# Another order of the engines' lists in a merged embedding and projection stage, with some rows normalised on GpSimd

## What was changed

The lists of TensorE, VectorE and ScalarE are written out in another order, with the same work on TensorE. GpSimd normalises tiles 6, 7, 10, 11, 14 and 15, which VectorE did, and ScalarE's doubling waits for them on a semaphore of their own. The statistics of a quarter's four tiles are aggregated together in `variance`. The copy of a stack to SBUF is two list entries, one for each pair of banks. The first value projection waits for seven turned pairs instead of eight; value projections stand among the units 5 to 15 and behind them, where they stood two behind each of the units 8 to 15. The cast of the masks stands ahead of the first row of VectorE. In the diff, "..." marks lines left out; the old lists stand in full above.

```diff
@@ -538,6 +538,7 @@
     rooted = k.sem("emb_rooted")
     inverted = k.sem("emb_rstd_made")
     xn_made = k.sem("emb_xn_made")
+    late_made = k.sem("emb_late_xn_made")
     doubled = k.sem("emb_doubled")
     turned = k.sem("emb_turned")
     rows_high = k.sem("emb_rows_high")
@@ -575,6 +576,11 @@
             nc.gpsimd.tensor_copy(place[:, :, :].rearrange("p x (t n) -> p (x t) n", n=DB), place_in).then_inc(place_kept, 1)
             for x in w:
                 x.split(pool)
+            for c in range(1, NQ):
+                pool.wait_ge(inverted, c + 1)
+                for t in range(TPQ * c + 2, TPQ * (c + 1)):
+                    nc.gpsimd.tensor_scalar(k.xn[:, t, 0:D], k.h[:, t, :], k.mv[:, t, 0:1], k.rstd[:, t:t + 1],
+                                            ALU.subtract, ALU.mult).then_inc(late_made, 1)
 
             pool.wait_ge(rows_made, NT)
             pool.wait_ge(masks_kept, 1)
@@ -583,14 +589,13 @@
 
         @block.tensor
         def _(te):
-            def embed_rows(first, last):
-                for t in range(first, last):
-                    te.wait_ge(onehot_made, t // TPQ + 1)
-                    if t >= 4:
-
-                        te.wait_ge(h_made, t - 3)
-                    nc.tensor.matmul(k.PS[:, B_ROWS + t % 4, 0:D], onehot[:, t * P:(t + 1) * P], table,
-                                     start=True, stop=True).then_inc(rows_made, 1)
+            def embed_rows(t):
+                te.wait_ge(onehot_made, t // TPQ + 1)
+                if t >= 4:
+
+                    te.wait_ge(h_made, t - 3)
+                nc.tensor.matmul(k.PS[:, B_ROWS + t % 4, 0:D], onehot[:, t * P:(t + 1) * P], table,
+                                 start=True, stop=True).then_inc(rows_made, 1)
 
             def turn(u):
                 te.wait_ge(doubled, u + 1)
@@ -614,9 +619,9 @@
                            k.xT, k.xl, slice(c * QW, (c + 1) * QW)).then_inc(made, 1)
 
             def project_v(t):
-                if t == 0:
+                if t < 2:
                     te.wait_ge(w[2].parts, 2)
-                    te.wait_ge(rows_low, NT // 2)
+                    te.wait_ge(rows_low, NT // 2 - 1 + t)
                 if t >= 2:
 
                     te.wait_ge(v_kept, t - 1)
@@ -655,38 +660,67 @@
                 mm.then_inc(stacked, 1)
 
             te.wait_ge(table_landed, 16 * 7)
-            embed_rows(0, 8)
...
+            for t in range(0, 10):
+                embed_rows(t)
+            for u in range(0, 2):
+                turn(u)
+            for t in range(10, 15):
+                embed_rows(t)
+            for n in range(0, 2):
+                project(n)
+            embed_rows(15)
             turn(2)
+            stack(0)
             turn(3)
-            project(1)
-            stack(0)
-            turn(4)
-            project(2)
             stack(1)
-            turn(5)
-            project(3)
+            for n in range(2, 4):
+                project(n)
+            for u in range(4, 6):
+                turn(u)
             stack(2)
-            turn(6)
             project(4)
             stack(3)
-            turn(7)
             project(5)
+            for u in range(6, 8):
+                turn(u)
             stack(4)
+            project_v(0)
             project(6)
+            project_v(1)
             stack(5)
-            for n in range(7, NU):
+            for n in range(7, 9):
                 project(n)
-                if n >= NU // 2:
-                    project_v(2 * n - NU)
-                    project_v(2 * n - NU + 1)
-                stack(n - 1)
-            stack(NU - 1)
+            project_v(2)
+            stack(6)
+            project(9)
+            project_v(3)
+            project(10)
+            stack(7)
+            for t in range(4, 6):
+                project_v(t)
+            project(11)
...
+            for t in range(11, 13):
+                project_v(t)
+            stack(14)
+            project_v(13)
+            stack(15)
+            for t in range(14, 16):
+                project_v(t)
 
         @block.vector
         def _(dve):
@@ -696,13 +730,13 @@
                 dve.wait_ge(rows_made, t + 1)
                 nc.vector.scalar_tensor_tensor(k.h[:, t, :], k.PS[:, B_ROWS + t % 4, 0:D], math.sqrt(D),
                                                pe[:, t, :], ALU.mult, ALU.add).then_inc(h_made, 1)
-                if t % TPQ:
-                    k.stat(dve, t - 1, h_made, t, before=t - 2 if t % TPQ > 1 else None)
+
+            def stat(t):
+                k.stat(dve, t, h_made, t + 1, before=None)
 
             def variance(c):
-                t = TPQ * c + TPQ - 1
-                k.stat(dve, t, h_made, t + 1, before=t - 1)
-                k.aggregate(dve, t)
+                for t in range(TPQ * c, TPQ * (c + 1)):
+                    k.aggregate(dve, t)
                 dve.wait_ge(k.mv_made, k.stat_count)
                 some = slice(TPQ * c, TPQ * (c + 1))
                 nc.vector.tensor_scalar(k.ve[:, some], k.mv[:, some, 1], 1e-5, None, ALU.add).then_inc(shifted, 1)
@@ -712,7 +746,7 @@
                 dve.wait_ge(rooted, c + 1)
                 nc.vector.reciprocal(k.rstd[:, some], k.sd[:, some]).then_inc(inverted, 1)
                 dve.wait_ge(inverted, c + 1)
-                for t in range(TPQ * c, TPQ * (c + 1)):
+                for t in range(TPQ * c, TPQ * (c + 1) - (2 if c else 0)):
                     nc.vector.tensor_scalar(k.xn[:, t, 0:D], k.h[:, t, :], k.mv[:, t, 0:1], k.rstd[:, t:t + 1],
                                             ALU.subtract, ALU.mult).then_inc(xn_made, 1)
 
@@ -732,13 +766,13 @@
                 nc.vector.tensor_tensor(parts[:, n % RING, 1, :], k.PS[:, B_QK + n % 2, :], parts[:, n % RING, 0, :].bitcast(F32),
                                         ALU.subtract).then_inc(low, 1)
 
-            def keep_stack(n):
+            def keep_stack(n, half):
 
                 m, mt, c = PROJ[n]
                 dve.wait_ge(stacked, n + 1)
-                for bank, pair in ((B_STACK, 0), (B_STACK + 2, 2)) if mt == 0 else ((B_STACK + 2, 4),):
-                    nc.vector.tensor_scalar(ks[:, pair:pair + 2, c * QW:(c + 1) * QW], k.PS[:, bank:bank + 2, :], k.cst[:, C_SHIFT:C_SHIFT + 1], None,
-                                            ALU.add).then_inc(k_kept, 1)
+                bank, pair = (B_STACK + 2 * half, 2 * half) if mt == 0 else (B_STACK + 2, 4)
+                nc.vector.tensor_scalar(ks[:, pair:pair + 2, c * QW:(c + 1) * QW], k.PS[:, bank:bank + 2, :], k.cst[:, C_SHIFT:C_SHIFT + 1], None,
+                                        ALU.add).then_inc(k_kept, 1)
 
             dve.wait_ge(landed, 16 * 2)
             for c in range(NQ):
@@ -747,51 +781,82 @@
                                         ALU.min, ALU.is_equal).then_inc(onehot_made, 1)
             for dst, c in ((k.identb, C_ID), (k.trib, C_TRI), (k.oneb, C_ONE)):
                 nc.vector.tensor_copy(dst[:, :], k.cst[:, c:c + P])
-            for t in range(4):
-                tile(t)
+            dve.wait_ge(masks_landed, 16)
+            nc.vector.tensor_copy(att["masks"][:, :, :, :], masks.rearrange("p (x h n) -> p x h n", x=3, h=2)).then_inc(masks_kept, 1)
+            tile(0)
+            stat(0)
+            tile(1)
+            stat(1)
+            tile(2)
+            stat(2)
+            tile(3)
+            stat(3)
             variance(0)
             tile(4)
-            tile(5)
+            stat(4)
             normalise(0)
-            tile(6)
+            for t in range(5, 7):
+                tile(t)
+            stat(5)
             tile(7)
+            for t in range(6, 8):
+                stat(t)
+            for t in range(8, 10):
+                tile(t)
             variance(1)
-            tile(8)
-            tile(9)
+            low_rows(0)
+            tile(10)
+            low_rows(1)
+            for t in range(11, 14):
+                tile(t)
             normalise(1)
-            low_rows(0)
-            low_rows(1)
-            tile(10)
-            tile(11)
+            tile(14)
+            stat(8)
+            low_part(0)
+            stat(9)
+            tile(15)
+            stat(10)
+            low_part(1)
+            stat(11)
             variance(2)
-            tile(12)
-            tile(13)
-            low_part(0)
+            low_rows(2)
+            stat(12)
+            low_rows(3)
             normalise(2)
-            low_rows(2)
-            low_rows(3)
-            tile(14)
-            tile(15)
+            stat(13)
+            keep_stack(1, 0)
+            keep_stack(1, 1)
+            low_part(2)
+            stat(14)
+            low_part(3)
+            low_rows(4)
+            stat(15)
+            low_rows(5)
             variance(3)
-            low_part(1)
             normalise(3)
-            low_rows(4)
...
             low_part(4)
-            keep_stack(3)
...
+            keep_stack(3, 0)
+            keep_stack(3, 1)
```

(170 more changed lines are left out.)

## What the kernel has to compute

```python
def _layernorm(x, axis=-1, eps=1e-05):
    m = jnp.mean(x, axis=axis, keepdims=True)
    v = jnp.var(x, axis=axis, keepdims=True)
    return (x - m) / jnp.sqrt(v + eps)

# _L0_tok_ref: h, 2048 x 192
emb = jnp.where((tokens < 64)[..., None], feat_emb, spec_emb)
out = emb * jnp.asarray(math.sqrt(d_model), emb.dtype) + pe[None, :, :]

# _L0_attn_ref, on the normalised rows
q = _split_heads(jnp.einsum('bsd,od->bso', x, Wq))
k = _split_heads(jnp.einsum('bsd,od->bso', x, Wk))
v = _split_heads(jnp.einsum('bsd,od->bso', x, Wv))
scores = jnp.einsum('bhid,bhjd->bhij', q, k) * norm
scores = jnp.where(causal, scores, -jnp.inf)
attn = jax.nn.softmax(scores, axis=-1)
```

## Baseline

| what | value |
|---|---|
| time, median of 3 runs | 830.48 us (828.95 to 832.25) |
| the profiled execution: its own time | 834.91 us |
| the profiled execution: span | 833.1 us |
| PE busy | 734.7 us (88%) |
| DVE busy | 565.6 us (68%) |
| ACT busy | 444.3 us (53%) |
| POOL busy | 115.1 us (14%) |
| granted clock of PE, mean | 0.929 |

### Its profile

The page is one execution under the profiler, slowest core; times in us unless marked ns, Lnnn a source line. Parts: engine busy times, 40 slices in busy tenths (PEclk is TensorE's granted clock), DMA queues, the critical chain, the costliest instruction groups (busy, mean ns, idle before and its releaser), DMA issues. The chain is left out here.

```text
span 833.1 us, 13933 instructions
## 1 busy us (share of the span) xinstructions
PE 734.7 (88%) x5168; PEld 488.9 (59%) x5168; DVE 565.6 (68%) x1283; ACT 444.3 (53%) x943; POOL 115.1 (14%) x89
## 2 busy tenths in 40 slices
PE   4789788898999999999898789999876899999992
PEld 4557533343343434343384458899535799999992
DVE  5864888797998989981086674166767666666650
ACT  1355234555777777779833359522442545555540
POOL 2000000000000000000003010000161015554562
PEclk9889569698999999999999799999996989999997
DMA  6000000000000000000011000000040134555534
GB/s 178 0 1 1 9 2 2 1 3 2 2 2 2 2 1 2 3 2 3 3 20 48 1 11 1 1 2 1 1 143 0 39 77 95 101 126 102 100 35 99
DMA packets 29141, 25.43 MB, mean 31 GB/s; under 512 B 7336, under 2 KB 26798, under 8 KB 28974
## 3 DMA queue, kind: packets, MB, share of 16 engines
q1 hardware_dynamic: 19812, 18.19, 7.8%
q0 software_dynamic: 6912, 4.72, 5.2%
q10 hardware_dynamic: 2352, 1.63, 0.7%
HBM read 18.04 MB, written 7.86 MB: 31 GB/s over the span
## 5 line engine op out<-in xcount | busy, mean ns | idle before, releaser
L1049 DVE TENSOR_REDUCE pmax<-PS 128x1 f32<-128x512 f32 (+3 forms) x432 | 252.6, 652 | 32.9 <-PE PS L975 20.1
L1088 ACT ACTIVATE probs<-PS 128x512 f32<-128x512 f32 x408 | 212.2, 610 | 99.7 <-PE PS L1009 67.2
L975 PE MATMUL PS<-ks,qs 48*128 48x512 f32 (+2 forms) x480 | 107.5, 478 | 11.9 <-DVE pmax L1049 7.4
L1035 PE MATMUL PS<-probs,v 128*32 128x512 f32 (+1 forms) x960 | 116.3, 567 | 1.5 <-ACT o L1091 1.4
L1009 PE MATMUL PS<-qs,ks 50*128 50x512 f32 (+1 forms) x480 | 97.3, 442 | 10.2 <-DMA qs<-mT 5.3
L975 PEld LDWEIGHTS PS<-ks,qs 48*128 48x128 f32 x480 | 48.6, 206 | 95.5 <-DVE pmax L1049 52.2
L2043 POOL DMA_INDIRECT row_sums<-expert_out,slot_index x48 | 77.8, 1622 | 118.4 <-DVE expert_out L2134 82.8
L1009 PEld LDWEIGHTS PS<-qs,ks 50*128 50x128 f32 x480 | 48.0, 201 | 48.5 <-ACT probs L1088 18.3
L2081 PE MATMUL PS<-wo_parts,hid_high 128*128 128x384 f32 x240 | 70.7, 364 | 6.2 <-issue 5.2
L282 POOL TENSOR_SCALAR xn<-h,mv,rstd 128x192 f32<-128x192 f32 x6 | 7.0, 1179 | 475.6 <-DVE rstd L311 389.8
L2141 DVE SCALAR_TENSOR_TENSOR hid_low<-PS,hid_high 128x320 fp32r<-128x320 f32 x96 | 45.1, 488 | 24.8 <-ACT hid_high L2240 24.3
(11 more groups left out here) (298 smaller groups left out, 1244.6 us busy)
## 6 DMA issues: line engine op xcount, KB each, us to landing
wo<-in_L_ffn_wo SPq DMA_DIRECT2D x8, 576.0 KB, 4.5
wi<-in_L_ffn_wi SPq DMA_DIRECT2D x8, 384.0 KB
wi<-in_L_ffn_wi SPq DMA_DIRECT2D x16, 192.0 KB
xn<-in_pe ACTq DMA_DIRECT2D x4, 384.0 KB, 6.1
row_sums<-h SPq DMA_DIRECT2D x2, 768.0 KB, 9.2
out<-row_sums SPq DMA_DIRECT2D x2, 768.0 KB, 6.1
qs<-mT SPq DMA_DIRECT2D x48, 4.0 KB
row_sums<-expert_out,slot_index POOLq DMA_INDIRECT x48, 3.6
```

What stands on the lines that cost most here:

```text
L975: mm = nc.tensor.matmul(k.PS[:, banks[i], at * width:(at + 1) * width], qs[rows, 2 * g + pair, qt * P:(qt + 1) * P], ks[rows, 2 * g + pair ...
L1035: mm = nc.tensor.matmul(k.PS[HROW * j:HROW * (j + 1), B_PV, start:start + cols], v[:, kt, row:row + HROW], probs[n % PROBS][:, j, at:at + ...
L1049: nc.vector.tensor_reduce(row[:, heads, kc], k.PS[:, bank, 0:width * len(pairs)].rearrange("p (a n) -> p a n", n=width), AX.X, ALU.max).th ...
L1088: nc.scalar.activation(dst, src, ACT.Exp, scale=SCALE).then_inc(exped, 1)
```

## Expected

The prediction took TensorE's idle time in the first half of the first stage as what can be won: 7.1 us of waits less 2 us of costs, 5.1 us off 830.5, gives 825.4 us, range 820.5 to 831.0.

## On the chip

New time over old: 0.9934, so faster.

| | before | after |
|---|---|---|
| time, median of 14 runs each | 828.99 us (825.57 to 832.43) | 823.05 us (819.77 to 825.92) |
| ratio to before | | 0.9934, 95% interval 0.9914 to 0.9954 |
| the profiled execution: its own time | 834.91 us | 825.08 us |
| the profiled execution: span | 833.1 us | 823.3 us |

The change makes the kernel faster by 0.66%, which is 5.5 us by the ratio; the two medians lie 5.94 us apart. The two profiled executions lie 9.8 us apart: that of the kernel before, 834.91 us, was slower than each of its 14 timed runs, and that of the kernel after is 2.0 us above its median. So the place of the gain has to be read stage by stage, and a stage length of one execution isn't a mean.

The account below looks back on a forecast made before the run.

Parts of the forecast that it names:

- The change acts where TensorE waits, up to about 56 us, and what the stage saves passes on whole: First stage: only TensorE's idle time in the first half can be won; attention starts behind a barrier, so savings pass whole.
- Four waits of 7.12 us can go: TensorE, first stage: 1.20 us ahead of the first projection, 2.61, 2.01 and 1.30 us ahead of stacks, together 7.12 us.
- The low parts ahead of quarter 1's normalisation win 1.20 us at the first projection: VectorE's list: quarter 0's low parts move ahead of quarter 1's normalisation, removing TensorE's 1.20 us wait before the first projection.
- GpSimd costs 1.74 us once, and with the masks' cast about 2 us: GpSimd takes 1.18 us a tile, VectorE 0.31; a quarter's last pair is 1.74 us later, about 2 us with the cast.
- The clock comes out even: TensorE's granted clock: counted as no gain or loss, though the same stack took 1.22 us in one place, 0.74 in another.
- a way to a slower kernel: First stage: three quarters each pay GpSimd's 1.74 us, a new wait opens, gaps move; 834 us; chance 0.11 for slower by over 0.5%.

## Afterwards

### Why the prediction was right, and which terms were off

The prediction was 825.4 us, 5.1 us less than the kernel before, in a range of 820.5 to 831.0; the kernel took 823.05 us against 828.99, a ratio of 0.9934 (0.9914 to 0.9954), which is 5.5 us. The direction and the main mechanism held: a new order takes waits away from TensorE in this stage. That the size agreed so well was luck. The sum was 7.1 us of waits won, 2 us of costs and nothing for the clock. In the two profiled executions it was 3.67 us of waits, no cost that can be measured, and 2.34 us of matmuls at a higher clock.

"The stage" below is the time from TensorE's first embedding matmul to attention's first reduction in one profiled execution. The "first half" of the order is each engine's list up to the stack of unit 4, the "second half" what stands behind it.

**The main cause is the new order of the lists.** With the new order and all rows normalised by VectorE, as before, the kernel took 822.86 us, ratio 0.9928 (0.9904 to 0.9952), the same as with the whole change within about 1.3 us. With GpSimd's rows alone in the old order it took 830.35 us, ratio 1.0018 (0.999 to 1.0046), no faster than before.

**Within the order, it is the second half that pays by itself.** It places value projections between the stacks and behind the last one, and splits a stack's copy into two entries of the list; no run separates these. The old first half with the new second half took 825.87 us, ratio 0.9966 (0.9947 to 0.9986). TensorE's idle time from the stack of unit 4 to the end of its list fell from 1.53 us to none. The new first half with the old second half took 828.88 us, ratio 0.9998 (0.9981 to 1.0014).

Point by point:

- *The change acts where TensorE waits, up to about 56 us, and what the stage saves passes on whole.* Right but for the end of the stage (below). The stage fell from 75.14 to 69.13 us, by 6.01, and the medians differ by 5.94 us. The near agreement is partly chance: the profiled spans differ by 9.8 us, and with the new first half alone the profiled stage was 5.7 us shorter while the median stayed. That savings pass on whole fits the runs, but single executions can't show it.
- *Four waits of 7.12 us can go.* Mis-sized. TensorE's idle time in the stage fell by 3.67 us, and 0.97 of these are at the end, outside the four waits. The waits of 2.01 and 1.30 us for copies of keys went, and so did the 1.20 us of the next point. The wait of 2.61 us for the copy of queries became 2.13 us, 4.8 us earlier in time. New ones came: 2.23 us ahead of the tenth embedded tile and 1.95 us ahead of the projection of unit 4.
- *The low parts ahead of quarter 1's normalisation win 1.20 us at the first projection.* Wrong. The wait is gone, but the projection began at 23.50 us instead of 23.18. TensorE's new list has ten embedded tiles ahead of the first turn, and the tenth needs a bank that VectorE frees behind its first normalisation of 2.43 us; the turns moved from 16.17 to 18.84 us. The prediction didn't follow the new list to that wait.
- *GpSimd costs 1.74 us once, and with the masks' cast about 2 us.* Wrong: with GpSimd and without it the kernel took the same time, 823.05 and 822.86 us. In this stage a tile took it 1.06 us, not 1.18. Its last pair took 2.11 us and was ready at 43.05 us, and the doubling that needs it began at 45.27, behind another entry of ScalarE. The masks' cast ended at 8.79 us, and VectorE's first row waited until 11.05 us for a load.
- *The clock comes out even.* Not so in the two profiled executions: 2.34 of the 6.01 us of the stage are busy time, as the same 332 matmuls took 63.78 us at a granted clock of 0.92 and 61.44 at 0.95. What the clock gives over many runs stays open. Its mean was 0.940 after and 0.937 before. Within one kernel 0.01 of it goes with 5.5 us, which would make this about 1.7 us, by this estimate; but a difference of this size also comes from the first 40 us of attention, at 0.65 after and 0.59 before, where VectorE is busy for 36 us and nothing comes sooner by it.
- *Left out: the end of the stage.* Before, the last stack's copy of keys, 1.28 us, stood between TensorE's last matmul and attention; after, two value projections run beside it. The end fell from 2.86 to 1.41 us. About 1.0 us of that is the order (runs with the old end at a granted clock of 1.00 took 2.44 us), the rest is clock.

The prediction also named a way to a slower kernel: each of three quarters pays GpSimd's 1.74 us, the later normalisation of quarter 1 opens a wait, and the old gaps only move. The first needed a quarter's chain to pass through GpSimd. It never did: the three pairs were ready 1.80, 0.66 and 2.22 us before ScalarE came to them. Quarter 1 was normalised at 23.83 us instead of 20.11, but its doubling at 26.62 stood behind a split that waited for TensorE. The gaps did move in part: 2.23 and 1.95 us of new waits.

What stays open: both halves of the order together saved 5.5 us, 2.5 us more than the halves by themselves, with an uncertainty of about 2.7 us by the three intervals (3.1 us with a standard error of 1.0 by the means). The waits explain a part: with the new first half alone, the old second half had 3.01 us of idle time instead of 1.53. The mean clock goes the same way (0.934 with that half, 0.940 with both), but idle matmuls put into the waits gave no gain that could be measured: ratio 0.9989 (0.9968 to 1.001) on top of the new first half, 1.0022 (1.0 to 1.0043) in the kernel before. That the clock joins the two halves was argued, and isn't shown.

### What to carry to other kernels

Where engines run fixed lists, price a new order by following the latest releaser of each entry: a wait that is taken away in one place can simply move, and an early half of a stage may gain nothing while the later half waits for its copies, as the 828.88 us of the new first half show here. Work that must be done anyway and depends on nothing recent (here the value projections) is worth trying in the waits and at the end, beside the last copy ahead of a barrier; here this half of the order brought 2.8 us by itself. Moving rows to a slower engine cost nothing here, where it had slack, and earns nothing when the relieved engine isn't what ends the waits; undo that part alone before crediting it.

### What the runs showed of the hardware

One profiled execution can mislead by more than the effect. The kernel with the new order up to the stack of unit 4 and the old one behind it had a stage (first embedding matmul to attention's first reduction) of 69.44 us, 5.7 us under that of before, while its median over 12 runs was the same. Its timeline shows a part of the reason:

```profile
19.71 0.42 PE L608 MATMUL PS<-cst,xn 128*128 128x128 f32 x1
19.92 2.48 PE L597 MATMUL PS<-v 70*128 70x192 f32 x10
22.11 0.52 PE L244 MATMUL PS<-xT,w_q_high 128*128 128x512 f32 x1
22.47 0.40 PE L244 MATMUL PS<-xl,w_q_high 128*128 128x512 f32 x1
```

Its first projection ran at 0.40 us a matmul and 0.23 us from one to the next, the full level of 2.4 GHz. In the changed kernel the same matmuls began 0.43 us apart, the low level of 1.2 GHz, until about 25.9 us. In both, the clock column reads 1.00 in that stretch, so early in these profiles the level has to be read from the spacing of the matmuls. The larger part came later, where the column, third from the end in these rows, does show it. The first three stretches are of the changed kernel, the other three of the kernel with the old second half:

```profile
32.00:36.00 4.00, 4.00 (x18) 2.94 (x11) 3.97 (x7) 1.11 (x3) 2.09 (x2) 0.61 0.00 0
36.00:40.00 4.00, 2.05 (x18) 1.33 (x16) 3.19 (x11) 3.52 (x5) 0.00 (x0) 0.93 0.00 0
40.00:44.00 4.00, 4.00 (x16) 2.43 (x17) 2.30 (x9) 1.00 (x3) 2.70 (x4) 0.61 0.01 4
...
32.00:36.00 4.00, 1.83 (x17) 1.10 (x15) 3.91 (x9) 3.25 (x5) 0.00 (x0) 1.00 0.00 0
36.00:40.00 4.00, 3.50 (x21) 2.41 (x22) 3.35 (x11) 1.32 (x5) 2.43 (x4) 1.00 0.02 4
40.00:44.00 4.00, 2.34 (x19) 1.41 (x18) 3.91 (x7) 3.27 (x6) 0.28 (x2) 1.00 0.00 0
```

The Trainium skill, "TensorE: Matmul & The Clock Gate", section "Part 1: The HAM clock gate", says that the gate runs free of the kernel's start, so that one kernel changes level at different points from run to run. The traces agree: with the same list of matmuls up to there, the full level was reached by 22.1 us in this execution, by 24.1 in one with idle matmuls further down its list, and at 25.9 in the changed kernel. The section also puts the cost of the ramp below 1% of a typical kernel's span. This agrees too: in the changed kernel TensorE was busy for 13.97 us up to 25.88 us, at most 7.0 us of which the full level would have saved, 0.8% of the span, by this estimate. Over 29 runs of the unchanged kernel before, one standard deviation was 2.3 us, 0.3%, and the mean clock spread from 0.932 to 0.946.

VectorE slowed beside GpSimd. Four normalised tiles took 1.25 us alone, 2.43 us while GpSimd split the weights, and two took 0.78 us beside GpSimd's normalising instead of 0.62. The Trainium skill, "Perfetto Trace Analysis", section "Optimizing Scalar/DVE Operations", says that the two engines share a read port of SBUF, so that moving work between them might not help. The times agree that it didn't help: with GpSimd 823.05 us, without it 822.86. They don't show the port to be the reason, as the move still relieved VectorE by 0.47 us a quarter, which TensorE had no wait to gain from.
